# Gather layers of a graph network: the row of positions for the block one-hots moves from PSUM to SBUF

**Trace summary.** One profiled execution on the slowest core, in us unless ns is written; L12 is line 12 of the kernel. 1 busy time (PEld: TensorE's weight loads), 2 busy tenths in 40 slices (PEclk: granted clock), 3 DMA queues, 4 the chain that ended last, 5 costly groups with the idle time before them and its releaser, 6 DMA issues. The chain is left out here.

```text
span 11645.4 us, 155715 instructions
## 1 busy us (share of the span) xinstructions
PE 8829.3 (76%) x43289; PEld 6204.9 (53%) x43290; DVE 8077.5 (69%) x21294; ACT 6175.3 (53%) x13915; POOL 7735.8 (66%) x6869
## 2 busy tenths in 40 slices
PE   3778888888888345666666677888888677888888
PEld 2444444445445334555555556655567556655567
DVE  7777777777776465555555677777776777777776
ACT  3656665556555254444333476655554676655543
POOL 4677788888888666666666456666665556666664
PEclk6567677777777556777777688899998788999998
DMA  6333333333333411111111111111111111111111
GB/s 144 31 46 35 35 37 37 38 37 38 38 38 38 90 24 24 24 24 24 24 23 22 30 25 23 24 25 25 25 23 21 33 23 24 25 24 25 25 23 28
DMA packets 635471, 385.98 MB, mean 33 GB/s; under 512 B 444354, under 2 KB 551156, under 8 KB 633361
## 3 DMA queue, kind: packets, MB, share of 16 engines
q0 software_dynamic: 437376, 242.62, 17.5%
q1 hardware_dynamic: 193436, 130.00, 4.3%
q10 hardware_dynamic: 3814, 3.37, 0.1%
HBM read 271.32 MB, written 104.16 MB: 32 GB/s over the span
## 5 line engine op out<-in xcount | busy, mean ns | idle before, releaser
L809 POOL DMA_INDIRECT mem<-xt,mem x4875 | 4618.7, 947 | 2844.2 <-issue 1273.3
L1156 PE MATMUL ps<-mem 128*128 128x294 f32 (+7 forms) x6750 | 2672.7, 496 | 1316.0 <-DVE mem L1726 750.0
L730 POOL DMA_INDIRECT table<-mem,idx x1925 | 3002.6, 1560 | 808.6 <-issue 540.0
L1726 DVE TENSOR_TENSOR mem<-mem,ps 128x294 f32 (+4 forms) x4416 | 2394.5, 542 | 1649.9 <-remote 1023.1
L951 ACT ACTIVATE mem<-iota_f,mem 128x128 f32<-128x128 f32 x4500 | 1413.7, 390 | 2537.1 <-remote 1075.0
L1156 PEld LDWEIGHTS ps<-mem 128*128 128x128 f32 (+1 forms) x6750 | 1173.1, 193 | 1981.1 <-issue 1723.0
L1709 DVE TENSOR_SCALAR mem<-ps,mem 128x294 f32<-128x294 int16 (+7 forms) x4050 | 2056.8, 510 | 0.0
L930 ACT COPY mem<-zero_c 128x564 f32<-128x564 f32 (+1 forms) x1428 | 994.3, 732 | 884.7 <-remote 503.8
L1174 PEld LDWEIGHTS ps<-mem,xs 128*128 128x128 f32 x6664 | 1206.0, 202 | 330.3 <-issue 219.4
L1174 PE MATMUL ps<-mem,xs 128*128 128x188 f32 x6664 | 1315.7, 338 | 51.2 <-issue 46.3
L1469 DVE TENSOR_TENSOR mem<-mem,ps 128x588 f32 (+3 forms) x1172 | 1055.6, 901 | 224.6 <-PE ps L1014 105.8
(11 more groups left out here) (184 smaller groups left out, 8926.1 us busy)
## 6 DMA issues: line engine op xcount, KB each, us to landing
mem<-xt,mem POOLq DMA_INDIRECT x4875
mem<-key_rows SPq DMA_DIRECT2D x385, 160.0 KB
table<-mem,idx POOLq DMA_INDIRECT x1925
table<-mem POOLq DMA_DIRECT2D x3, 6304.0 KB
mem<-table SPq DMA_DIRECT2D x42, 448.0 KB, 5.2
xt<-xs SPq DMA_DIRECT2D x9, 896.0 KB
w_d<-mem SPq DMA_DIRECT2D x2, 1562.5 KB, 12.4
mem<-in_x_dram SPq DMA_DIRECT2D x185, 12.0 KB
```

The source lines that it names most:

```text
L730: pool.indirect_dma_start(out=tables[i % NTAB][:, :], out_offset=bass.IndirectOffsetOnAxis(ap=idx[:, i % (IDXS * GC):i % (IDXS * GC) + 1], ...
L809: pool.indirect_dma_start(out=gbuf[:, o:o + F], out_offset=None, in_=xt[l][:, :], in_offset=bass.IndirectOffsetOnAxis(ap=src_q[q % 2].bitc ...
L1156: last = pe.matmul(ps_d[b % PSD][:, 0:w], lo_l[:, r * P:(r + 1) * P], blk_l[:, r * DT:r * DT + w], start=(k == 0), stop=(k == parts - 1))
L1726: ins = v.tensor_tensor(at, at, new, ALU.add)
```

**Starting point.**

| | us |
|---|---|
| time, median of 2 runs (10321.97 to 10329.54) | 10325.76 |
| span of the profiled execution | 11645.4 |
| TensorE matmuls busy in it | 8829.3 |
| VectorE busy in it | 8077.5 |
| GpSimd busy in it | 7735.8 |
| ScalarE busy in it | 6175.3 |

**Computes.**

```python
# x: (12500, 64); src, dst, edge_type_2, edge_weight, edge_weight_n2: (400000,); dst is sorted
# layer 0: attention, summed by source
s0 = sigmoid(concat(x[src], rel[edge_type_2]) @ att_w + att_b)
x = layernorm(x + tanh(segment_sum(s0 * x[dst], src, 12500) @ W_w.T + W_b))
# layer 1: sums by destination, then a linear layer (a node without edges keeps its x)
agg, deg = segment_sum(x[src], dst, 12500), segment_sum(ones, dst, 12500)
x = layernorm(x + where(deg > 0, agg, x) @ W.T + b)
# layers 2 and 3: weighted sums by destination
x = layernorm(x + segment_sum(x[src] * edge_weight[:, None], dst, 12500))
x = layernorm(x + segment_sum(x[src] * (edge_weight_n2 * edge_weight)[:, None], dst, 12500))
```

**Modification.** The buffer `iota2`, which only the stage of layer 0 uses, grows from 256 to 294 words per partition. After that stage VectorE copies the 588 int16 positions from their PSUM bank into it, once. The block one-hots of the three gather layers then read their positions from this SBUF row. The one-hots of the gathered groups (line 1682) and all one-hots of layer 0 still read the PSUM bank.

```diff
-        iota2 = sb("iota2", [P, 2 * P])
+        iota2_places = sb("iota2", [P, DX // 2])
+        iota2, places = iota2_places[:, 0:2 * P], iota2_places[:, :].bitcast(I16)
...
             v.tensor_tensor(fold, ident[:, 0:F], ident[:, F:P], ALU.add)
+            link(v.tensor_copy(places, iota_p))
             v.wait_ge(att_c, 2)
...
-                        v.tensor_scalar(blk_l[:, r:r + DX], iota_p[:, 0:DX], kd_q[q % 2][:, at:at + 1], None,
+                        v.tensor_scalar(blk_l[:, r:r + DX], places[:, 0:DX], kd_q[q % 2][:, at:at + 1], None,
                                         ALU.is_equal).then_inc(blk_done[l], 1)
...
-                        ins = v.tensor_scalar(blk_l[:, r * DT:r * DT + w], iota_p[:, 0:w], kd_q[q % 2][:, at + k:at + k + 1], None,
+                        ins = v.tensor_scalar(blk_l[:, r * DT:r * DT + w], places[:, 0:w], kd_q[q % 2][:, at + k:at + k + 1], None,
                                               ALU.is_equal)
```

**After the run.** Slower: a run takes 0.79% more time than it did.

The changed kernel takes 10405.82 us (median of 2 runs, 10403.18 to 10408.46) against 10325.76 us before: the ratio is 1.0079, with a 95% interval of 1.005 to 1.0108. It is about 80 us slower.

The account below looks back on a forecast made before the run. The prediction took VectorE as the tighter engine in the two float32 gather layers: about 580 us of shorter comparisons, 55% of it reaching the end, so 10326 - 320 = 10010 us (rounded), range 9720 to 10460.

Parts of the forecast that it names:

- VectorE is the tighter engine in the float32 layers: Last layer, middle 1400 us: VectorE busy 1039.78, waiting only 58.5 for TensorE's sums; TensorE waits 177.4 for VectorE's block adds.
- some 80%: Gather layers: 921 gathers, 873 us busy, need about 0.3 us between two, so fill some 80% of the 1400 us stretch.
- the comparisons run at the doubled rate: Float32 block comparisons, SBUF to SBUF: at most the bfloat16 time, about 256 ns less at 490 elements, 154 at 294.
- 720 had been added up: VectorE's saving over all widths: roughly 580 us in two float32 layers, and perhaps another 140 in the bfloat16 layer.
- 55% of the float32 saving, 320 us: Share of the 580 us saved in two float32 layers that was taken to reach the kernel's end.
- comparisons could hold up GpSimd: Gather layers: 4.6 SBUF-to-SBUF comparisons per group might each hold GpSimd 0.35 us; chance of slower by over 2%: 0.21.
- the way to a slower kernel: Two layers of 325 groups: period 7.9 us instead of 7.6 adds about 200 us, 10520 us; slower by over 2%: 0.21.
- a gap of 1.35 us in the group's period: Gather layers: a group's five gathers were taken to fill 6.25 us of a period near 7.6.
- the short comparisons of the first stage: First stage: 5-element SBUF comparisons beside a busy GpSimd showed no hold, but were called too short to settle it.

**Why the prediction was wrong.**

The cause, outright: the gather layers are bound by GpSimd, which issues 4875 gathers back to back, 0.947 us each and 0.305 us apart. VectorE's comparisons, though up to 31% shorter from SBUF, are not on the path; and because they now run at a doubled rate from SBUF to SBUF, many gathers that begin beside one are held up. The mean gather rose from 946 to 962 ns, together 78.9 us, and the kernel became 80 us slower. The measured 10406 us lies inside the forecast range of 9720 to 10460 us, near its slow end; the direction was wrong all the same.

- **That VectorE is the tighter engine in the float32 layers: wrong, and this is the step that failed.** It was read from a profiled execution that ran 1320 us longer than the timed runs, in which GpSimd stood still for 1530 us (584 for TensorE to free buffers, 946 for a releaser that the trace does not name). In an undisturbed trace of the same comparisons from PSUM (the kernel with the copy into SBUF but no use of it, 10329.4 us) VectorE is busy 1267 of 1400 us in the last layer, and GpSimd, with its issue, all 1400. The figure of "some 80%" for the gathers was that of the long execution; in the undisturbed one it was 100%. The rows that would have told it stand in the trace of before: 4013.5 us to the first gather, plus 4875 times 1.252 us, plus 210 us between and behind the layers, is 10326.5, the timed 10325.76. VectorE and TensorE are not far behind: with every fifth gather left out, a float32 layer became only 74 us of 2034 shorter.
- **That the comparisons run at the doubled rate: right.** In the median 490 elements into float32 take 470 ns instead of 722, 252 less where 256 was forecast, and 294 take 367 instead of 518, 151 less for 154. The means, 501 and 373 ns, are higher because some comparisons were held while a gather ran; VectorE saved 594 us where 720 had been added up.
- **That 55% of the float32 saving, 320 us, reaches the end: wrong, none did.** The gain became idle time: VectorE's wait for TensorE's block sums in 1400 us of the last layer grew from 76.4 to 212.5 us, while TensorE waited for gathered rows to land.
- **That comparisons could hold up GpSimd: the mechanism was right, both terms of its sum were off.** Forecast as the way to a slower kernel was a hold of 0.35 us for each of 4.6 comparisons per group, 1.6 us, of which a gap of 1.35 us in the group's period would swallow most; two layers would then lose 200 us. That gap was the long execution's and was not there in the timed runs, and the hold was far smaller: the two float32 layers together became 67 us longer, 0.10 us per group. The two errors worked against each other, so that 200 us comes as near to the measured 80 as it does is luck. What matters is whether a gather begins while a comparison runs: with 300 ns or more of it left a gather took 1085 ns on average against 944 beside comparisons from PSUM, but only 211 of 4875 gathers met that; all 1223 that began beside a comparison make up 68 of the 79 us. The forecast saw no hold beside the short comparisons of the first stage and left the question open. The trace of before had a sign of one elsewhere: 142 gathers that began beside VectorE's multiplication of two SBUF operands took 998 ns on average, against 946 beside the comparisons from PSUM.
- **Shown by undoing a part:** with 3300 of the comparisons reading SBUF at the single rate (an odd number of rows with gaps) the gathers had a mean of 948 ns and the kernel took 10330.5 us, beside 10328.0 for the kernel before. With every fifth gather left out, so that GpSimd waits for others, the same change made the kernel faster, 9672.2 against 9770.4 us.

The Trainium skill, "SBUF — State Buffer", section "Who interferes with whom", lets whichever of the two starts first keep the shared ports for its whole instruction. Here the first half agrees for gathers that began at least 0.1 us after the comparison (all 49 such gathers that found 300 ns or more of it left took more than 964 ns, against 944 undisturbed), and the second does not: see the last section.

**What to carry to other kernels.**

Before reading which engine binds, hold the profiled span against the timed runs; where they differ, add up the suspected chain from its single instructions (count times busy plus issue) and see whether it makes the timed figure, as 4013.5 + 4875 × 1.252 + 210 did here. An engine that is 76% busy can be the bound if its idle time is its own issue, and one that is 90% busy need not be. While GpSimd issues DMAs back to back, a faster VectorE instruction from SBUF to SBUF may not be free (here it cost 16 ns per gather): positions in PSUM, or a layout that keeps the single rate, cost VectorE time that may be spare.

**What the hardware showed that was not expected.**

- A gather and a comparison stand in each other's way only in parts of a gather. In the changed kernel the 490-element float32 comparisons that began in the first 0.4 us of a gather took their usual time (208 of them, 5 ns or less from the median on average), those that began 0.5 to 0.6 us into it took 154 ns longer on average, and no comparison of 294, 392 or 490 elements into float32 took more than 244 ns over its median, though the gather had up to 0.5 us to run. The other way round, of the 211 gathers that found 300 ns or more of a comparison left, 112 took more than 964 ns; the 99 others all began within 0.1 us of the comparison's start.
- SBUF alone does not give the doubled rate; the shape of the source counts too: 294 positions in SBUF as one run took 373 ns on average, as 3 rows of 98 with gaps 511, from PSUM 517.
- At the single rate, too, VectorE can hold a gather when it reads two SBUF operands: beside the multiplication of weights into one-hots (412 ns for 240 elements, 327 for 160) a gather took 1002 ns on average in the kernel with all block comparisons from PSUM, against 944 beside those comparisons.
